# Two banks for transposed probabilities, three for scores, and another order on ScalarE in odd steps

### What does this kernel compute?

```python
def _L1_xattn_ref(q_in, k_in, v_in, Wq, Wk, Wv, Wo):
    ...
    q, k, v = (proj(q_in, Wq), proj(k_in, Wk), proj(v_in, Wv))
    score = jnp.einsum('bhqd,bhkd->bhqk', q, k) / jnp.sqrt(jnp.float32(DIM_KEY))
    p = jax.nn.softmax(score, axis=-1)
    out = jnp.einsum('bhqk,bhkd->bhqd', p, v)
    out = out.transpose(0, 2, 1, 3).reshape(b, s, HEADS * DIM_KEY)
    return out @ Wo
...
x = x + jnp.tanh(g_xattn[1]) * _L1_xattn_ref(_layernorm(x, axis=-1), ctx_1024, ctx_1024, ...)
```

### What does the change do?

One of the four score banks becomes a second bank for transposed probabilities. The score bank of a step is now counted through all batches, since 16 isn't a multiple of 3. A transpose waits for the copy before the last one. ScalarE's work of a step is put into two functions; in odd steps the exponentials come first, then the copy and the cast of z, and in even steps the order is as it was.

```diff
-    SC = 4
+    SC = 3
...
-        ps_pT = t.ps("ps_pT", [P, TT, TT, P])
+        ps_pT = [t.ps(f"ps_pT{i}", [P, TT, TT, P]) for i in range(2)]
...
-                                ins = nc.tensor.matmul(ps_scores[(s + j) % SC][:, qt, :],
+                                ins = nc.tensor.matmul(ps_scores[(STEPS * b.n + s + j) % SC][:, qt, :],
...
-                            pe.wait_ge(pT_done, b.at()(STEPS, s - 3))
+                            pe.wait_ge(pT_done, b.at()(STEPS, s - 4))
...
-                                    last = nc.tensor.transpose(ps_pT[:, kt, qt, :],
+                                    last = nc.tensor.transpose(ps_pT[r % 2][:, kt, qt, :],
...
+                def transposed(b, s):
+                    exists, r = step(b, s - 3)
+                    if exists:
+                        z, j = r // 2, r % 2
+                        act.wait_ge(pT_full, b.at()(STEPS, s - 3 + 1))
+                        if j == 0 and z % 2 == 0:
+
+                            act.wait_ge(z_full, b.at(-1 if s < 3 else 0)(ZP, z // 2 - ZB // 2 + 1))
+                        nc.scalar.copy(pT[:, z % ZB, :, j, :], ps_pT[r % 2][:].rearrange("p k q c -> p k (q c)")).then_inc(pT_done, 1)
+
+                def exponentials(b, s):
+                    if b.on(0):
+                        act.wait_ge(minus_max_done, b.at()(STEPS, s + 1))
+
+                        act.wait_ge(probs_done, b.at()(STEPS, s - EB + 1))
+                        for qt in range(TT):
+                            nc.scalar.activation(exps[:, s % EB, qt, :], ps_scores[(STEPS * b.n + s) % SC][:, qt, :], ACT.Exp,
+                                                 bias=minus_max[:, s % SB, qt:qt + 1], scale=1.0,
+                                                 accum_out=sums[:, s % SB, qt:qt + 1]).then_inc(exp_done, 1)
+                        act.wait_ge(exp_done, b.at()(2 * STEPS, 2 * s + 2))
+                        act.sem_inc(scores_free, 1)
+
                 def body(b):
                     for s in range(STEPS):
                         for slot, m, off in outlets:
                             if slot == s and b.on(off) and m[0] not in "VO":
                                 outlet(b, m, off)
-                        exists, r = step(b, s - 3)
-                        if exists:
...
-                            nc.scalar.copy(pT[:, z % ZB, :, j, :], ps_pT[:].rearrange("p k q c -> p k (q c)")).then_inc(pT_done, 1)
+                        if s % 2:
+                            exponentials(b, s)
+                        transposed(b, s)
                         exists, r = step(b, s - 6)
                         if exists and r % 4 == 3:
...
                             nc.scalar.copy(zT[0][:, b.par(off), 2 * zp:2 * zp + 2, :], ps_z[:, :, :]).then_inc(z_hi_done, 1)
-                        if b.on(0):
-                            act.wait_ge(minus_max_done, b.at()(STEPS, s + 1))
...
+                        if s % 2 == 0:
+                            exponentials(b, s)
...
-                    nc.vector.tensor_reduce(minus_max[:, s % SB, :], ps_scores[s % SC][:, :, :], axis=AX.X,
+                    nc.vector.tensor_reduce(minus_max[:, s % SB, :], ps_scores[(STEPS * b.n + s) % SC][:, :, :], axis=AX.X,
                                             op=ALU.max, negate=True).then_inc(minus_max_done, 1)
```

### Where does the old version spend its time?

One profiled execution on the slowest core, in us unless ns is written; L12 is line 12 of the kernel. 1 busy time (PEld: TensorE's weight loads), 2 busy tenths in 40 slices (PEclk: granted clock), 3 DMA queues, 4 the chain that ended last, 5 costly groups with the idle time before them and its releaser, 6 DMA issues. The chain is left out here.

```text
span 4052.0 us, 88614 instructions
## 1 busy us (share of the span) xinstructions
PE 3547.0 (88%) x30931; PEld 3045.4 (75%) x30931; DVE 2509.2 (62%) x6703; ACT 2722.3 (67%) x6945; POOL 1581.5 (39%) x1904
## 2 busy tenths in 40 slices
PE   6888888888888857659999999999999986977989
PEld 5777777777777743448888888888888865976989
DVE  4656665666666548955555555565555546689766
ACT  5777777777777738636666666666666652487767
POOL 3666666666666632113333333333333330000000
PEclk8999999999999978979999999999999997999999
DMA  2000010001001012430000000001000004432333
GB/s 72 25 30 28 28 41 27 28 30 38 28 28 38 19 40 73 139 103 27 28 27 27 27 27 27 27 30 35 31 27 27 22 19 151 157 110 84 115 106 119
DMA packets 178714, 209.35 MB, mean 52 GB/s; under 512 B 13153, under 2 KB 151137, under 8 KB 178274
## 3 DMA queue, kind: packets, MB, share of 16 engines
q1 hardware_dynamic: 178274, 203.68, 15.7%
HBM read 133.37 MB, written 70.25 MB: 50 GB/s over the span
## 5 line engine op out<-in xcount | busy, mean ns | idle before, releaser
L1109 POOL TENSOR_TENSOR a_probs<-a_exps,a_inv_sums 128x512 f32<-128x512 f32 x512 | 535.4, 1046 | 802.9 <-DVE a_inv_sums L1082 798.4
L677 POOL TENSOR_TENSOR a_probs<-a_exps,a_inv_sums 128x512 f32<-128x512 f32 x512 | 532.3, 1040 | 437.3 <-DVE a_inv_sums L640 402.1
L987 ACT ACTIVATE a_exps<-a_ps_scores,a_minus_max 128x256 f32<-128x256 f32 x1024 | 480.2, 480 | 181.0 <-DVE a_minus_max L1065 181.0
L534 ACT ACTIVATE a_exps<-a_scores_masked,a_minus_max 128x256 f32<-128x256 f32 x1024 | 515.1, 508 | 114.6 <-DVE a_minus_max L621 113.3
L973 ACT COPY a_pT<-a_ps_pT 128x512 f32<-128x512 f32 x512 | 301.9, 590 | 293.0 <-PE a_ps_pT L928 288.5
L621 DVE CUSTOM_DVE_ANT_0 a_scores_masked<-a_ps_scores,a_minus_mask 128x256 f32<-128x256 f32 x1024 | 389.3, 417 | 104.6 <-PE a_ps_scores L409 74.0
L528 ACT COPY a_pT<-a_ps_pT 128x512 f32<-128x512 f32 x512 | 297.5, 581 | 185.3 <-PE a_ps_pT L444 185.0
L444 PE MATMUL a_ps_pT<-c_ident,a_probs 128*128 128x128 f32 x2048 | 332.9, 286 | 71.4 <-POOL a_probs L677 71.4
L928 PE MATMUL a_ps_pT<-c_ident,a_probs 128*128 128x128 f32 x2048 | 323.2, 280 | 33.9 <-ACT a_pT L973 33.8
L1065 DVE TENSOR_REDUCE a_minus_max<-a_ps_scores 128x2 f32<-128x512 f32 x512 | 344.2, 677 | 4.3 <-PE a_ps_scores L893 3.0
L444 PEld LDWEIGHTS a_ps_pT<-c_ident,a_probs 128*128 128x128 f32 x2048 | 226.1, 143 | 145.4 <-POOL a_probs L677 92.4
(11 more groups left out here) (347 smaller groups left out, 12353.8 us busy)
## 6 DMA issues: line engine op xcount, KB each, us to landing
a_ctx<-in_ctx SPq DMA_DIRECT2D x64, 256.0 KB, 3.3
x<-a_x_new SPq DMA_DIRECT2D x64, 256.0 KB, 2.1
xn<-a_xn_new SPq DMA_DIRECT2D x64, 256.0 KB, 2.1
f1u_xT_hi<-xT_dram SPq DMA_DIRECT2D x64, 256.0 KB, 2.7
f1u_xT_lo<-xT_dram SPq DMA_DIRECT2D x64, 256.0 KB, 3.0
a_x<-in_x SPq DMA_DIRECT2D x32, 256.0 KB, 3.7
a_x_res<-in_x SPq DMA_DIRECT2D x32, 256.0 KB, 3.0
f0u_xn<-xn SPq DMA_DIRECT2D x16, 512.0 KB, 3.9
```

Source lines behind the costliest of these rows:

```text
L534: nc.scalar.activation(exps[:, s % EB, qt, :], scores_masked[:, s % MB, qt, :], ACT.Exp, bias=minus_max[:, s % SB, qt:qt + 1], scale=-1.0, ...
L677: nc.gpsimd.tensor_tensor(probs[:, r % PB], exps[:, r % EB], inv_sums[:, r % SB, :].unsqueeze(2).broadcast_to([P, TT, S]), ALU.mult).then_ ...
L987: nc.scalar.activation(exps[:, s % EB, qt, :], ps_scores[s % SC][:, qt, :], ACT.Exp, bias=minus_max[:, s % SB, qt:qt + 1], scale=1.0, accu ...
L1109: nc.gpsimd.tensor_tensor(probs[:, r % PB], exps[:, r % EB], inv_sums[:, r % SB, :].unsqueeze(2).broadcast_to([P, TT, S]), ALU.mult).then_ ...
```

### What were the times without the change?

| | before |
|---|---|
| median of 3 runs | 4058.07 us (4056.99 to 4061.81) |
| the profiled execution, its own time | 4053.79 us |
| its span in the trace | 4052.0 us |
| granted TensorE clock, mean of the span | 0.967 |
| TensorE matmul busy, whole span | 3547.0 us (88%) |
| ScalarE busy, whole span | 2722.3 us (67%) |
| TensorE matmul busy, 1900 to 3100 us | 1167.05 of 1200 us |
| ScalarE busy, same stretch | 787.92 us |
| VectorE busy, same stretch | 704.04 us |

### Did it help?

Run time went up by 2.3%.

The changed kernel takes 4154.11 us (median of 4 runs, 4150.59 to 4160.36), the kernel before 4058.65 us in the same comparison: 1.0232 times as long, 95% interval 1.0219 to 1.0245. That is 95 us slower; 4104 us had been predicted, 46 us slower, and 4126 us was the upper end of the range.

A forecast was written before the change was run, and what follows sets the result against it. The prediction took TensorE to bound the second attention layer. It summed 4058 us before, 38 us for the later projection and 8 us for shifted copies to 4104 us, with 4078 to 4126 us in 8 of 10 cases.

The forecast's parts named there:

- TensorE bounds the layer: Second attention layer: TensorE bounds it, with few waits, 20.6 us for the copy and 15.9 us for low zT in 1300 us.
- The second bank for transposed probabilities: Transposes: it removes copy waits, at most 0.76 us a batch, some 24 us; what is saved is waited for elsewhere.
- Step 5's exponentials: Ahead of the output projection: cast of z, low half and projection come 1.19 us later, 32 x 1.19 = 38 us.
- The longer wait: At the output projection: only the delay was counted, 1.19 us a batch, 38 us; the sum had no clock term.
- The other odd steps: Where exponentials await their maximum, the copy follows, shifting next K cast and exponentials 0.48 us; half counted, 0.25 x 32 = 8 us.
- The other side: Projection not waiting for cast of z, or chain brought forward: 24 us kept, 4034 us; faster by over 0.2% given 0.09.

### Why the kernel became 95 us slower, and where the prediction went wrong

The main cause is the new order of ScalarE's work in odd steps, exponentials ahead of copy and cast of z, and above all in step 5, ahead of the output projection (the matmuls by Wo, granule O, in steps 6 and 8). The order alone, with the banks of before, cost all of it (1.0234 times the time of before, against 1.0232 for the whole change). With step 5 alone put back to the old order the kernel went from 4154.11 to 4093.43 us.

46 us more had been predicted and 95 us came. The prediction failed in two terms of its sum: it put the clock after the longer wait at nothing, where it cost about 22 us, and it put the seven other odd steps at 8 us, where they cost 35 us.

Point by point:

- **TensorE bounds the layer, and a wait of it there counts in full.** Right. The layer grew by 2.9 us a batch, and putting step 5 back, which took 1.12 us off the projection's wait (2.06 to 0.94 us), took 57 us off the layer: 36 us of wait, and 21 us of the low clock told below.
- **The second bank for transposed probabilities takes away up to 24 us of waits, and nearly all of it is waited for elsewhere.** Right. With the two bank counts changed and ScalarE's order left alone the kernel took 0.9993 times the time of before (0.9983 to 1.0002): 20.6 us of waits for the copy went in a stretch of 1300 us, and 9.5 us more at the output projection and 9.0 us at the scores came.
- **Step 5's exponentials delay the cast of z and so the output projection by 1.19 us a batch, 38 us in all.** Right in mechanism and size: from the exponentials of step 4 to the projection the trace shows 4.75 us after and 3.63 us before, 1.12 us more, 36 us in 32 batches. The projection's wait itself grew by more, from 0.59 to 2.06 us, as it also takes up what the transposes no longer wait for: with the two bank counts changed alone it was 0.94 us.
- **The longer wait costs its length and nothing more.** Wrong: this is the term that the sum lacked. The prediction took TensorE's speed after the wait for given. But a wait of 0.59 us had become one of 2.06 us, and at nearly every second one TensorE's granted clock fell to 0.50 (1.2 GHz) for about 3 us: 14 matmuls in 3 us instead of 26, 1.41 us lost each time, 15 times in the layer, 21 us. With six matmuls whose result is overwritten (1.65 us) put into the wait, the projection started no later, the clock stayed at 1.00 (2.4 GHz) and the layer took 1595.8 instead of 1619.4 us, 24 us less; the whole kernel took 4122.18 instead of 4154.11 us. This and the longer wait together are most of the 60 us that step 5 alone gave back. The Trainium skill, "TensorE: Matmul & The Clock Gate", section "Part 1: The HAM clock gate", says that a hardware monitor sets the array's clock to 1.2 or 2.4 GHz by how busy TensorE has been lately; the traces agree with it in so far as inside the layer the clock fell to 0.50 only at long waits (15 times) and stayed at 1.00 once they were filled.
- **The other odd steps cost 0.25 us a batch, 8 us in all.** Wrong in size: they cost 35 us (with only step 5 put back the kernel took 4093.43 us, 1.0086 times the time of before, and its layer 35.4 us more than before). The prediction named the copy that follows the exponentials instead of filling their wait. It is there, but larger than counted: with step 11 put back as well the kernel became another 15 us faster (14 us by the layer's length). It had overlooked the steps 1, 9 and 13, where copy and cast of z come late as well and hold up the next K cast or VectorE's copy of v, which TensorE's granules (the projections that it does between the heads) wait for: with steps 1, 5, 9 and 13 put back the kernel took 1.0033 times the time of before, 21 us less than with step 5 alone (19 us by the layer's length).
- **The other side, a gain of 24 us because earlier exponentials bring the chain forward.** It didn't come about: in no version with the new order did the time fall below that of before.

How steps 11 and 13 hold up TensorE can be read in the changed kernel's timeline. In step 11 the exponentials have waited 1.42 us for their maximum, the copy at 2440.87 follows them, and the K cast follows the copy. In step 13 the exponentials, now first, wait 0.23 us for GpSimd, the cast of z and then the K cast stand behind them, and VectorE makes the low half of z ahead of that of K. So the v granule of step 15, which needs the bank that K used, waits 0.30 us:

```profile
2439.68 0.48 ACT L977 ACTIVATE a_exps<-a_ps_scores,a_minus_max 128x256 f32<-128x256 f32 x1 [1.42 <-DVE a_minus_max L1074]
...
2440.87 0.59 ACT L969 COPY a_pT<-a_ps_pT 128x512 f32<-128x512 f32 x1 [0.17 <-ACT a_exps L977]
...
2441.35 0.59 ACT L959 CAST a_kT_hi<-a_ps_misc 128x512 fp32r<-128x512 f32 x1
...
2444.55 0.47 ACT L977 ACTIVATE a_exps<-a_ps_scores,a_minus_max 128x256 f32<-128x256 f32 x1 [0.23 <-POOL a_probs L1118]
...
2446.16 0.59 ACT L998 CAST a_zT_hi<-a_ps_z 128x512 fp32r<-128x512 f32 x1
...
2446.64 0.61 ACT L959 CAST a_kT_hi<-a_ps_misc 128x512 fp32r<-128x512 f32 x1
...
2447.39 0.68 DVE L1035 TENSOR_TENSOR a_kT_lo<-a_ps_misc,a_kT_hi 128x512 fp32r<-128x512 f32 x1
...
2448.13 0.50 PE L72 MATMUL a_ps_misc<-a_wv_hi,a_cT_lo 128*128 128x512 f32 x1 [0.30 <-DVE a_kT_lo L1035]
```

Step 1 does the same to the v granule of step 3: the cast of z and its low half come late, VectorE's copy of v behind them, and the granule's weight load waits 0.27 us for it.

```profile
2457.17 0.59 ACT L998 CAST a_zT_hi<-a_ps_z 128x512 fp32r<-128x512 f32 x1
...
2457.79 0.69 DVE L1097 TENSOR_TENSOR a_zT_lo<-a_ps_z,a_zT_hi 128x512 fp32r<-128x512 f32 x1 [1.34 <-ACT a_zT_hi L998]
...
2459.16 0.69 DVE L1031 COPY a_v<-a_ps_misc 128x512 f32<-128x512 f32 x1
...
2459.91 0.19 PEld L72 LDWEIGHTS a_ps_misc<-a_wv_hi,a_cT_lo 128*128 128x128 f32 x1 [0.27 <-DVE a_v L1031]
```

How the 21 us of steps 1, 9 and 13 divide can be read from one batch of each trace. From the transposes of step 3 to the scores of step 4 it is 2.42 us in the changed kernel (2459.28 to 2461.70), as much with steps 5 and 11 put back, and 1.93 us with steps 1, 5, 9 and 13 put back: 0.49 us a batch, 16 us, which is put down to step 1. From the transposes of step 15 to the scores of step 0 it is 2.36 us with steps 5 and 11 put back (2421.93 to 2424.29) and 2.19 us with the old order everywhere and the new banks (2405.49 to 2407.68): 0.17 us a batch, 5 us, which is put down to step 13. Nothing is left for step 9. This goes by the place in the batch; no run put these steps back one by one.

The 95 us are thus about 36 us of longer wait ahead of the projection, 21 to 24 us of low clock at it, and 35 us from the other odd steps (21 in steps 1, 9 and 13; the 13 us left in steps 3, 7, 11 and 15 agree with the 14 to 15 us of step 11). It stays open why the clock falls at nearly every second wait of the same length and not at each; nothing was tried on that.

### What carries over to other kernels?

In an engine's fixed list, what moves ahead delays all that it overtakes. So price each overtaken instruction by its most urgent reader, in every step in which it occurs, and not only in the step where the wait is largest. When a change makes one wait of a nearly saturated TensorE longer, add a term for the clock after it, read the granted clock beside the busy time, and test it by putting matmuls whose result is overwritten into the wait. Before a buffer is spent on a wait, look at what comes next: here the output projection and the scores were released by chains that didn't pass through that buffer, and they took up nearly all that it saved.

### What did the runs show of the hardware?

- One wait of 2.06 us in a batch of 50 us, with TensorE busy nearly all of the rest, was enough for the granted clock to fall to 0.50 for about 3 us, at nearly every second such wait. In the fall looked at closely it began inside the wait: the clock was 0.81 in the wait's last half us. Waits of 0.59 us (before) and of 0.94 us (with the banks alone, or with step 5 put back) were followed by no fall between 1900 and 3100 us.
- With the order of ScalarE alone changed, no single wait was that long: one of 1.32 us and one of 0.59 us stood 1.2 us apart, and the clock fell there as well (0.83 in a window of 10 us, nine times from 1900 to 3100 us against 12).
- With 1.65 us of matmuls put into that wait of 2.06 us, of which 0.46 us were left, the falls in the layer were gone, and extra work made the kernel about 31 us faster, 24 us of it in the layer.
- At half clock TensorE's busy time hardly changes (2.95 against 3.00 us in 3 us), since each matmul of the projection is busy for longer (0.41 against 0.28 us): the number of matmuls shows the loss, 14 against 26.
